# Weight products, segment masks and last positions placed among the first score tiles of a graph-network kernel

### Which function is being tuned?

```python
x = layernorm(x + L0(x, edge_index, W, attn, W_out))
x = layernorm(x + L1(x, edge_attr, edge_index, W_edge, W_n2m, Wq, bq, Wk, bk, Wv, bv, We, Wskip, bskip, Wbeta, W_m2n))
# L0: h = x @ W per head; e = leaky(h[src].a_src + h[dst].a_dst); softmax of e over the edges of each dst;
#     out = segment_sum(alpha * h[src]) @ W_out
# L1: m = x @ W_n2m.T; q, k, v of m; alpha = softmax over each dst of q[dst].(k[src] + e) * scale;
#     out = segment_sum((v[src] + e) * alpha); x_r = m @ Wskip.T + bskip
#     beta = sigmoid([out, x_r, out - x_r] @ Wbeta.T); return (beta * x_r + (1 - beta) * out) @ W_m2n.T
```

### What does the change do?

The three blocks and the clearing block go. One block, `head_pass`, stays ahead of the main block: it issues all loads, makes constants and the source and destination columns. The rest becomes three parts of the main plan, `Weights`, `Masks` and `Positions`. Their steps stand ahead of given score tiles; node steps begin with tile 2 and the finder with tile 22 of the plan. The small tiles lie in the part of `store` that tiles 72 and up fill later. The last positions are now computed once, not once for each of four heads.

```diff
+LOADS = 16 * (1 + 4 + 6 + 3 + 1 + 3 + 5)
+def head_pass(nc, c, ctx, io):
+    with nc.Block() as block:
+        def _(sp):
+                sp.dma_start(w.dsti, rows).then_inc(idx_loads, 16)
+                sp.dma_start(w.srci, src.rearrange("(t e) -> t e", e=EDGES)).then_inc(idx_loads, 16)
...
+                sp.wait_ge(dve_done, 4)
+                sp.dma_start(w.previ[1:TILES, :], rows[0:TILES - 1, EDGES - 1:EDGES]).then_inc(c.edge_loads, 16)
...
+        def _(act):
...
+            act.wait_ge(turned, 1)
+            for k, out in enumerate((c.src_col, c.dst_col)):
+                act.activation(out[:, :], c.psum[:, 0, k * 256:k * 256 + TILES], ACT.Copy).then_inc(turned, 1)
...
+class Weights:
+    def tensor(self, pe):
+            if s == 1:
+                pe.wait_ge(c.ldd, LOADS)
...
+            if s == 2:
+                pe.wait_ge(self.own_sem, self.SPREAD)
...
+            if s == 3:
+                pe.wait_ge(self.own_sem, self.FUSED)
...
+            if s == 4:
+                pe.wait_ge(self.own_sem, self.MIXED)
...
+    def vector(self, dve):
+            if s == 0:
+                dve.wait_ge(c.ldd, LOADS)
...
+                dve.sem_inc(self.ready, 1)
...
 class Nodes:
+                if n == 0:
+                    pe.wait_ge(self.weights.ready, self.weights.NODES_READY)
 class Score:
+                if n == 0:
+                    pe.wait_ge(self.made.ready, self.made.HEADS_READY)
...
+                if n == FREE:
+                    act.wait_ge(self.made.ready, self.made.ALL_READY)
...
+MADE_AT = (-5, -5, 0, 2, 4)
+MASKS_AT = (1, 6, 8, 10, 12)
+POSITIONS_AT = (14, 16, 18, 20)
+NODES_FROM, FINDER_FROM = 2, 22
+def start_of(score, finder, nodes, made, masks, positions):
+    before = {}
+    for at, part in ((MADE_AT, made), (MASKS_AT, masks), (POSITIONS_AT, positions)):
+        for t, entry in zip(at, part):
+            before.setdefault(t, []).append(entry)
+    steps = [e for e in score]
+    plan = []
+    for at, tiles in ((Score.FIRST, NODES_FROM), (NODES_FROM, FINDER_FROM), (FINDER_FROM, Score.LAST)):
+        part = steps[at - Score.FIRST:tiles - Score.FIRST]
+        share = round(len(nodes) * len(part) / (Score.LAST - NODES_FROM)) if tiles < Score.LAST else len(nodes)
+        now = [] if at < NODES_FROM else nodes[:share]
+        nodes = nodes[len(now):]
+        lists = [now, part] + ([finder] if at == FINDER_FROM else [])
+        for n, entry in blend(lists):
+            if n == 1:
+                plan += before.pop(entry[1], [])
+            plan.append(entry)
...
-        setup(nc, c, io)
-        index_pass(nc, c, io)
-        position_pass(nc, c)
-        clear_semaphores(nc, c)
+        head_pass(nc, c, ctx, io)
         main_pass(nc, c, io, out)
```

More of the change, by code:

```diff
@@ L68, in done @@
         at_least(self.eng, self.sem, self.n)
[L71 to L76, removed]
 def blend(lists):
@@ L90 @@
 class Core:
[L93 to L98, removed]
-    def semaphore(self, nc, ctx, name):
[L101 to L111, removed]
-        def sem(name):
[L114 to L150, removed]
@@ new lines, in semaphore, with __init__, take @@
+    def semaphore(self, nc, ctx, name):
+        return ctx.enter_context(nc.semaphore(name))
+FREE = 72
+class Scratch:
+    def __init__(self, c):
+        flat = c.store[:, FREE:TILES, :].rearrange("p t d -> p (t d)")
+        used = 0
+        def take(rows, *shape, dt=F32):
+            nonlocal used
+            size = math.prod(shape)
+            part = flat[0:rows, used:used + size]
+            used += size
+            assert used <= (TILES - FREE) * SW
+            if dt != F32:
+                part = part.bitcast(dt)
+            if len(shape) == 2:
+                part = part.rearrange("p (a b) -> p a b", a=shape[0])
+            if len(shape) == 3:
+                part = part.rearrange("p (a b d) -> p a b d", a=shape[0], b=shape[1])
+            return part
+        self.w_n2m = take(P, D)
+        self.w_sq = take(P, 4, DM)
+        self.w_sqT = take(P, 4, DM)
+        self.w_m2n = take(P, 2, DM)
+        self.w_skipn = take(P, D)
+        self.w_edge = take(RAD, 2, RAD)
+        self.w_e = take(P, RAD)
+        self.w_eT = take(RAD, DM)
+        self.attn = take(P, H, 2 * HD)
+        self.prod = take(P, 2, H, HD)
+        self.kv = take(P, 2, 2 * DM)
+        self.b_kv = take(P, 2 * DM)
+        self.bq_xr = take(P, 2 * DM)
+        self.b_ext = take(P, D + 1)
+        self.beta = take(P, 3)
+        self.wb = take(P, 1)
+        self.wa = take(P, 1)
+        self.bs_cols = take(P, P)
+        self.zero = take(P, P)
+        self.mean_w = take(P, P)
+        self.out_mean = take(P, 1)
+        self.dsti = take(TILES, EDGES, dt=I32)
+        self.srci = take(TILES, EDGES, dt=I32)
+        self.previ = take(TILES, 1, dt=I32)
+        self.nexti = take(TILES, 1, dt=I32)
+        self.edgei = take(H, 2, TILES, dt=I32)
+        self.edgef = take(H, 2, TILES)
+        self.dstf = take(TILES, EDGES)
+        self.prevf = take(TILES, 1)
+        self.nextf = take(TILES, 1)
+        self.row = take(TILES, 4, P)
+        self.islast = take(TILES, EDGES)
+        self.posi = take(TILES, EDGES, dt=I32)
+        self.posf = take(TILES, EDGES)
+        self.basei = take(TILES, 1, dt=I32)
+        self.placei = take(P, EDGES, dt=I32)
+        self.fwd = take(TILES, EDGES)
+        self.bwd = take(TILES, EDGES)
+        self.top = take(TILES, EDGES)
+        self.inside = take(TILES, EDGES)
+        self.picked = take(TILES, P)
@@ new lines, with sem, _ @@
+LOADS = 16 * (1 + 4 + 6 + 3 + 1 + 3 + 5)
+EDGE_LOADS = 16 * 4
+def head_pass(nc, c, ctx, io):
+    w = c.scratch
+    dst, src = io["dst"], io["src"]
+    rows = dst.rearrange("(t e) -> t e", e=EDGES)
+    def sem(name):
+        return c.semaphore(nc, ctx, "head_" + name)
+    idx_loads, pool_done, dve_done, turned = (sem(n) for n in ("idx_loads", "pool_done", "dve_done", "turned"))
+    with nc.Block() as block:
+        @block.sync
+        def _(sp):
+            with nc.allow_non_contiguous_dma(reason="400 first and last dst of the tiles and a few short weight rows, once"):
+                sp.dma_start(w.dsti, rows).then_inc(idx_loads, 16)
+                sp.dma_start(w.srci, src.rearrange("(t e) -> t e", e=EDGES)).then_inc(idx_loads, 16)
+                for k in range(2):
+                    sp.dma_start(c.wh[:, k, 0:D].rearrange("p (h d) -> p h d", h=H),
+                                 io["L0_gnn_W"][:, k * P:(k + 1) * P, :].rearrange("h i d -> i h d")).then_inc(c.ldd, 16)
+                sp.dma_start(w.attn.rearrange("p h d -> p (h d)"),
+                             io["L0_gnn_attn"].rearrange("(a h) d -> a (h d)", a=1).to_broadcast([P, H * 2 * HD])).then_inc(c.ldd, 16)
+                for k, name in enumerate(("Wq", "Wk", "Wv", "Wskip")):
+                    sp.dma_start(w.w_sq[:, k, :], io["L1_gnn_" + name]).then_inc(c.ldd, 16)
+                for k in range(2):
+                    sp.dma_start(w.w_m2n[:, k, :], io["L1_gnn_W_m2n"][k * P:(k + 1) * P, :]).then_inc(c.ldd, 16)
+                sp.dma_start(w.w_e, io["L1_gnn_We"]).then_inc(c.ldd, 16)
+                for k in range(3):
+                    sp.dma_start(w.beta[:, k:k + 1], io["L1_gnn_Wbeta"][:, k * DM:(k + 1) * DM].rearrange("a d -> d a")).then_inc(c.ldd, 16)
+                sp.dma_start(w.w_n2m, io["L1_gnn_W_n2m"]).then_inc(c.ldd, 16)
+                for k in range(2):
+                    sp.dma_start(w.w_edge[:, k, :], io["L1_gnn_W_edge"]).then_inc(c.ldd, 16)
+                for k in range(2):
+                    sp.dma_start(c.wo[:, k, :], io["L0_gnn_W_out"][k * P:(k + 1) * P, :]).then_inc(c.ldd, 16)
+                sp.wait_ge(dve_done, 4)
+                sp.dma_start(w.previ[1:TILES, :], rows[0:TILES - 1, EDGES - 1:EDGES]).then_inc(c.edge_loads, 16)
+                sp.dma_start(w.nexti[0:TILES - 1, :], rows[1:TILES, 0:1]).then_inc(c.edge_loads, 16)
+                for k, e in ((0, 0), (1, EDGES - 1)):
+                    sp.dma_start(w.edgei[:, k, :], dst.rearrange("(a t e) -> a t e", a=1, e=EDGES)[:, :, e].to_broadcast([H, TILES])).then_inc(c.edge_loads, 16)
+        @block.scalar
+        def _(act):
+            with nc.allow_non_contiguous_dma(reason="one bias column"):
+                for out, name in ((w.bq_xr[:, 0:DM], "bq"), (w.bq_xr[:, DM:2 * DM], "bskip"), (w.b_kv[:, 0:DM], "bk"), (w.b_kv[:, DM:2 * DM], "bv")):
+                    act.dma_start(out, io["L1_gnn_" + name].rearrange("(a d) -> a d", a=1).to_broadcast([P, DM])).then_inc(c.ldd, 16)
+                act.dma_start(w.bs_cols[:, 0:1], io["L1_gnn_bskip"].rearrange("(d a) -> d a", a=1)).then_inc(c.ldd, 16)
+            act.wait_ge(turned, 1)
+            for k, out in enumerate((c.src_col, c.dst_col)):
+                act.activation(out[:, :], c.psum[:, 0, k * 256:k * 256 + TILES], ACT.Copy).then_inc(turned, 1)
+            act.activation(c.src_next[:, :], c.psum[:, 0, 0:TILES], ACT.Copy, bias=1.0).then_inc(turned, 1)
```

(221 more changed lines are left out.)

421 lines of the change are left out of this document (179 added, 242 removed).

### Where does the old version spend its time?

The page is one execution under the profiler, slowest core; times in us unless marked ns, Lnnn a source line. Parts: engine busy times, 40 slices in busy tenths (PEclk is TensorE's granted clock), DMA queues, the critical chain, the costliest instruction groups (busy, mean ns, idle before and its releaser), DMA issues. The chain is left out here.

```text
span 1404.1 us, 29049 instructions
## 1 busy us (share of the span) xinstructions
PE 1205.4 (86%) x7386; PEld 1067.1 (76%) x7386; DVE 1047.3 (75%) x3864; ACT 807.8 (58%) x2583; POOL 840.8 (60%) x1060
## 2 busy tenths in 40 slices
PE   3089999999998699989999699999999993888881
PEld 2079888888886577777777599999999992777771
DVE  3567666666678788888897688888888877777771
ACT  0045665656656865656567466666666675455552
POOL 0188888888883454555453666666666633377775
PEclk9589999999999899999999899999999997899996
DMA  1178888788884377778776766666666632555541
GB/s 47 44 232 253 277 261 267 247 269 265 260 256 155 107 229 242 243 237 253 224 248 214 229 197 195 198 195 195 200 193 200 199 100 82 159 164 168 172 158 59
DMA packets 208940, 277.09 MB, mean 197 GB/s; under 512 B 40060, under 2 KB 140563, under 8 KB 208777
## 3 DMA queue, kind: packets, MB, share of 16 engines
q1 hardware_dynamic: 188793, 224.13, 50.7%
q0 software_dynamic: 19264, 50.85, 12.7%
q10 hardware_dynamic: 720, 0.26, 0.1%
HBM read 159.73 MB, written 117.12 MB: 197 GB/s over the span
## 5 line engine op out<-in xcount | busy, mean ns | idle before, releaser
L665 PE MATMUL banks<-m_ext,node_XT 128*128 128x257 f32 x1568 | 379.2, 385 | 0.0
L665 PEld LDWEIGHTS banks<-m_ext,node_XT 128*128 128x128 f32 x1568 | 287.4, 193 | 33.2
L691 DVE SCALAR_TENSOR_TENSOR node_X<-banks,node_be,node_X 128x256 f32<-128x256 f32 x392 | 169.8, 474 | 111.4 <-ACT node_be L619 82.9
L594 POOL TENSOR_TENSOR node_r<-node_vv,half 128x4 f32<-128x4 f32 (+1 forms) x202 | 213.7, 1058 | 16.8
L625 ACT ACTIVATE node_XT<-banks 128x512 f32<-128x512 f32 x196 | 117.4, 599 | 161.3 <-PE banks L655 121.5
L589 POOL TENSOR_SCALAR node_vv<-node_mv 128x4 f32<-128x4 f32 (+1 forms) x202 | 54.7, 271 | 201.1 <-DVE node_mv L699 186.9
L655 PE MATMUL banks<-ident,node_X 128*128 128x128 f32 x784 | 122.8, 280 | 45.2 <-DVE node_X L705 30.3
L684 DVE BATCH_NORM_STATS2 node_st<-node_X 128x6 f32<-128x256 f32 x392 | 145.6, 413 | 20.0 <-DMA node_X<-in_x 19.6
L632 ACT ACTIVATE node_sq<-node_X 128x256 f32<-128x256 f32 x392 | 158.3, 410 | 0.0
L606 ACT ACTIVATE node_X<-node_X,node_r 128x256 f32<-128x256 f32 x326 | 146.1, 497 | 2.4 <-POOL node_r L594 2.3
L655 PEld LDWEIGHTS banks<-ident,node_X 128*128 128x128 f32 x784 | 96.3, 149 | 57.9 <-DVE node_X L705 32.4
(11 more groups left out here) (265 smaller groups left out, 2790.6 us busy)
## 6 DMA issues: line engine op xcount, KB each, us to landing
node_X<-in_x SPq DMA_DIRECT2D x196, 256.0 KB
out<-node_X SPq DMA_DIRECT2D x196, 256.0 KB
ring<-rows SPq DMA_DIRECT2D x300, 128.0 KB
rows<-ring SPq DMA_DIRECT2D x100, 256.0 KB
rows<-ring SPq DMA_DIRECT2D x200, 128.0 KB
MB<-keeps SPq DMA_DIRECT2D x40, 320.0 KB, 5.4
MB<-picks SPq DMA_DIRECT2D x50, 128.0 KB
MB<-in_src SPq DMA_DIRECT2D x25, 195.3 KB
```

Of the source, the lines that this page charges most:

```text
L594: pool.tensor_tensor(r[:, s % 4, NT * lo:NT * hi], v, self.c.half[:, NT * lo:NT * hi], ALU.pow).then_inc(self.roots, 1)
L665: last = pe.matmul(ps[:, NT * o + k, 0:D + 1], self.XT[:, o, k * D + h * P:k * D + (h + 1) * P], c.m_ext[:, h, :], start=(h == 0), stop=(h ...
L691: last = dve.scalar_tensor_tensor(out=X[:, n % U, k, :], in0=ps[:, b + k, 0:D], scalar=self.be[:, n % 4, k:k + 1], in1=X[:, n % U, k, :], ...
```

### How fast was the old version?

| what | value |
|---|---|
| profiled execution, own time | 1405.94 us |
| its span in the trace | 1404.1 us |
| mean granted TensorE clock | 0.952 of full speed |
| TensorE matmul busy | 1205.4 us (86%) |
| VectorE busy | 1047.3 us (75%) |
| ScalarE busy | 807.8 us (58%) |
| GpSimd busy | 840.8 us (60%) |

### What happened to the run time?

The kernel now needs 2.8% less time.

The changed kernel takes 1367.25 us, median of 10 runs (1365.03 to 1385.91), against 1410.24 us before (10 runs, 1406.79 to 1415.07): a ratio of 0.9715 with a 95% interval of 0.9683 to 0.9746. The profiled execution took 1364.42 us, with a span of 1362.6 us.

A forecast was written before the change was run, and what follows sets the result against it. The prediction took the start as a serial ping-pong without overlap and the score stage as bound by TensorE. It summed 48 - 8 - 2 to about 38 to 41 us, from 1410.4 to 1370 us, range 1358 to 1382.

The forecast's parts named there:

- The serial start goes, and the first score tile comes about 48 us earlier: Kernel start: one block left, first gather near 15.5 us, first score tile near 27 to 28 us, about 48 us earlier.
- About 8 us of TensorE work and 2 us of waits are given back: Score stage: later weight products and mask and position transposes add about 8 us of TensorE; waits subtracted as 2 us.
- The term of the waits: First 22 tiles: TensorE's in-order queue waits for VectorE's dependent steps, perhaps 1 to 5 us more.
- VectorE's added work is hidden: Score stage: VectorE gets some 16 us of masks and positions, and has 35% of its time free.
- A shift of the score stage's end passes to the end of the kernel: After the last score product (434 us before): later stages only follow, so its shift should pass to the kernel's end.
- The way to the other side: In-order waits stall nearly like the old blocks, VectorE bounds remaining tiles: at or above 1411 us; within 0.5% 0.03, slower 0.02.

The follow-up runs named there:

- second trace: The changed kernel run once more, unaltered, beside the other kernels on one chip: 1369.48 us (4 runs), ratio 0.9715 to the kernel before; its profiled run took 1375.34 us.

### Why was the prediction right?

The forecast was 1370 us in 1358 to 1382; 1367.25 was measured. Point by point:

- **The serial start goes, and the first score tile comes about 48 us earlier.** Right: 50.0 us, from 76.05 to 26.05 us. This is the main cause of the outcome. With all the moved work kept in the new program but put ahead of the first tile in every queue, so that nothing of it is among tiles, the kernel took 1378.8 us, against 1407.47 before and 1369.48 for the full change, all on one chip. So 28.7 of 38.0 us come without anything placed among tiles: from one block instead of four with their barriers and waits, from gathering while the weights are multiplied, and from computing the last positions once and not for each head (VectorE's two scans took 1.20 and 1.18 us before, 0.42 and 0.39 in that kernel). No run separates these. In the traces 21.0 of the 28.7 us lie ahead of the last score product (434.4 against 413.4 us), the rest behind it. The other 9.3 come from placing work among tiles. Terms of the first part can be read in the trace before: 5.4 us from issuing the index loads to having them (38.36 to 43.81 us), 3.2 us from the table of last positions to the first gather (61.44 to 64.63), 11.4 us from that gather to the first tile, ahead of which TensorE's queue had a node step that started at 75.14 us. The last term is filled rather than gone: in the changed kernel it is 10.0 us, with weight products in it.
- **Placing work among tiles.** It is the masks and positions that pay. With the weight products alone put in front, the first tile came 12 us later (38.4 us) and yet the time was 1371.34 us, not to be told from 1369.48, while the kernel with masks and positions in front as well took 1378.8.
- **About 8 us of TensorE work and 2 us of waits are given back.** The term of the waits was sized too small: the stage from first tile to last score product grew by 14.5 us. TensorE's busy time in it rose by 7.6 us, near the 8 of the forecast; its idle time rose by 6.9 us, not by 2 or at most 5, and two gaps at the first tiles, 9.4 us together, make up more than that. (The forecast's sum, 48 - 8 - 2, is 38 us, which gives 1372; its "38 to 41" and 1370 don't follow from its terms, which with waits of 1 to 5 us give 35 to 39.) The forecast looked for waits on VectorE's dependent steps. The trace shows waits in which ScalarE and VectorE resume up to 7.3 us after the end of the product that they need, because the semaphore counts up late. With the first gathers limited to five tiles ahead of TensorE, one of the two gaps vanished and the kernel took 1361.43 us, 8.1 less. With all steps in front, a like hand-over 4.4 us late vanished as well when the gathers were limited. So limiting the gathers takes late hand-overs away, but a long run of gathers is neither enough nor needed for each: with all steps in front, products that ended at 26.89 and 31.84 us, in the middle of such a run, were handed over within 0.04 us, and with the gathers limited one gap of 4.2 us stayed. How gathers hold up a hand-over no run shows.
- **VectorE's added work is hidden.** The trace agrees: TensorE is busy 99.63 of 100 us in the middle of the stage, VectorE 72.66. VectorE's busy time in the stage rose by 22.4 us, against some 16 in the forecast, which named masks and positions alone.
- **A shift of the score stage's end passes to the end of the kernel.** It did, and 6.0 us more came behind it in the first pair of traces (35.5 us at the last score product, 41.5 in the spans). The forecast had no such term. That the time came so near 1370 is partly luck: these 6.0 us, and 2.0 more at the first tile, made up for the 4.5 us that the give-back was under-sized by. From the last score product to the last output product, two traces of the kernel before took 942.1 and 947.7 us, six of kernels with the change 933.5 to 942.0. Whether the later stages truly are shorter, and why, stays open: the change edits little there, and one stage end moved by 9 us between two traces of one kernel.
- **The way to the other side**, that the in-order waits would cost nearly as much as the blocks did, did not come about: the 9.4 us of gaps are a fifth of the 50 gained.

### What carries over to other kernels?

A serial head costs more than its busy time: count its load waits, its barriers and the time until the first tile of the main part, since most of this gain (28.7 of 38.0 us) came with the head's steps still in front of the first tile, in one block and with the gathers started before its products were done. Only then ask whether its steps must stand among the tiles; here the weight products could as well have stood in front. When gathers are set free to run ahead, check what the other engines do meanwhile: a limit of five tiles instead of ten was worth 8.1 us here, but the same limit where nothing drains the gathers brought no gain.

### What did the runs show of the hardware?

Hand-overs from TensorE to ScalarE and VectorE, otherwise mostly within 0.05 us, were up to 7.3 us late at the start of the changed kernel (8.8 in its second trace), while GpSimd issued 18 gathers back to back. The semaphores counted up that late, so it isn't ScalarE or VectorE that is slow. In four traces with that run of gathers VectorE or ScalarE resumed between 40.2 and 41.9 us, 1.6 to 3.2 us behind the end of the last gather instruction at 38.4 to 38.9 us. In one of them the DMA engines were only 32% busy, so their share doesn't tell when it happens; and in the same one two hand-overs in the midst of the run, at 26.93 and 31.88 us, were prompt.

In the changed kernel the run's last gather instruction ends at 38.57 us, and yet the DMA engines are 94% busy in 37 to 41 us. The Trainium skill, page "Perfetto Trace Analysis", section "DMA Instruction — SWDGE (GPSIMD)", says that such an instruction's end in a profile is the end of writing descriptors and not of moving data. The trace agrees: the queue of the gathers still moved 0.24 MB between 38.6 and 41 us (packets, MB, share of 16 engines):

```profile
q0 software_dynamic: 99, 0.24, 31.8%
```

TensorE's granted clock fell behind an idle stretch: with 0.10 us of work in 37 to 41 us, it was 1.00 (2.4 GHz) until 41.8 us and 0.50 (1.2 GHz) in 41.9 to 48.6 us. The eight products of 128x260 recorded in 20 to 45 us, which come right behind the two gaps, took 0.64 us in the median, against 0.38 over the whole stage.
